# Third expert layer routed in two halves, with 24 results brought among its last rows

### What does this kernel compute?

```python
def _L1_ffn_ref(x, Wr, W1, b1, W2, b2):           # layers 3 and 6, E=8, K=2
    probs = softmax(einsum('bsd,ed->bse', x, Wr))
    topv, topi = jax.lax.top_k(probs, K)
    combine = sum(topv[..., None] * one_hot(topi, E), axis=2)
    def body(acc, params):
        w1, bb1, w2, bb2, ce = params
        h = gelu(einsum('bsd,dh->bsh', x, w1) + bb1)
        y = einsum('bsh,hd->bsd', h, w2) + bb2
        return (acc + ce[..., None] * y, None)
...
x = x + 0.5 * _L0_ffn_ref(_layernorm(x), ...)
x = x + 0.5 * _L1_ffn_ref(_layernorm(x), ...)     # layer 3: changed
x = x + _L1_attn_ref(_layernorm(x), ...)          # the gated layer
x = x + 0.5 * _L1_ffn_ref(_layernorm(x), ...)     # layer 6
```

### What was edited?

Layer 3 becomes a layer in halves like layer 6: 40 pairs of which 24 are pure, gathers up to eight pairs ahead instead of four. Its results 0 to 23, which the gated layer's first three steps use, are brought and added among its pairs 32 to 39, three to a pair. The gated layer no longer brings or adds them. The rows of bias that the gated layer needs (`gau_rows`) are made by GpSimd ahead of the gathers of layer 3 instead of behind them. The logits of layer 3 are laid out by halves. Layer 6 adds 16 results among its pairs 32 to 39 instead of 24 among its pairs 28 to 39, and results lie in sixteen places instead of eight. ScalarE waits for the stores of layer 3 before it writes the first heads over their buffers.

```diff
--- before.py
+++ after.py
@@ -165,7 +165,7 @@
         W = 2 * P
         UNITS = T // P + E
         PURE = T // P // 2 - E // 2
-        PAIRS = dict(moe0=UNITS // 2, moe2=UNITS // 2, moe3=-(-(2 * T // W + E - 1)), moe6=UNITS)
+        PAIRS = dict(moe0=UNITS // 2, moe2=UNITS // 2, moe3=UNITS, moe6=UNITS)
         BODY = 8
         YRING = 4
         TOK = 16
...
@@ -469,13 +469,14 @@
                     early()
             return after(NS - 1)
 
-        def ln_logits(pe, s, router):
+        def ln_logits(pe, s, router, of):
 
             def logits(i):
                 pe.wait_ge(*s.at("copied", i + 1))
                 pe.wait_ge(pr["wc"], 1)
                 for t in range(TPS * i, TPS * (i + 1)):
-                    last = nc.tensor.matmul(bank[6][:, E * t:E * t + E], xnT[:, P * t:P * t + P], router,
+                    at = E * place(of, t)
+                    last = nc.tensor.matmul(bank[6][:, at:at + E], xnT[:, P * t:P * t + P], router,
                                             start=True, stop=True)
                 return last
             return logits
@@ -576,24 +577,24 @@
         GATHERED, YSTORED, BROUGHT = ([[0] for i in range(n)] for n in (BODY, YRING, TOK))
         xdram, ydram = {}, {}
 
-        def tiles_of(stage, t):
-
-            return 1 if stage != "moe3" and t % (UNITS // 2) == UNITS // 2 - 1 else 2
+        def tiles_of(t):
+
+            return 1 if t % (UNITS // 2) == UNITS // 2 - 1 else 2
 
         def gathered_by(s, t):
 
             return gathered[t % BODY], GATHERED[t % BODY][s["index"]] + \
-                sum(16 * tiles_of(s["stage"], u) for u in range(t % BODY, t + 1, BODY))
+                sum(16 * tiles_of(u) for u in range(t % BODY, t + 1, BODY))
 
         def stored_by(s, r, pairs):
 
             return ystored[r], YSTORED[r][s["index"]] + 16 * len(range(r, pairs, YRING))
 
-        for name, k, ring in (("moe0", 1, TOK), ("moe2", 1, TOK), ("moe3", 2, TOK), ("moe6", 2, 2 * QUAD)):
+        for name, k, ring in (("moe0", 1, TOK), ("moe2", 1, TOK), ("moe3", 2, TOK), ("moe6", 2, TOK)):
             xdram[name] = nc.dram_tensor(f"xrows_{name}", [T, k * P], F32 if k == 1 else BF16, kind="Internal").ap()
             ydram[name] = nc.dram_tensor(f"y_{name}", [PAIRS[name] * W, P], F32, kind="Internal").ap()
             for i in range(BODY):
-                GATHERED[i].append(GATHERED[i][-1] + sum(16 * tiles_of(name, t) for t in range(i, PAIRS[name], BODY)))
+                GATHERED[i].append(GATHERED[i][-1] + sum(16 * tiles_of(t) for t in range(i, PAIRS[name], BODY)))
             for i in range(YRING):
                 YSTORED[i].append(YSTORED[i][-1] + 16 * len(range(i, PAIRS[name], YRING)))
             for i in range(TOK):
@@ -607,6 +608,13 @@
                   .rearrange("p (c t) -> p c t", t=PART) for i in range(2)]
         ysb = arena[:, 4096:4096 + YRING * W].rearrange("p (k j n) -> p k j n", k=YRING, j=2)
         ytok = rt[:, 0:8, :].rearrange("p a (k n) -> p (a k) n", n=P)
+        ytok_loop = sb("ytok_loop", [P, 4, P])
+
+        def brought_to(s, n):
+
+            i = n % s["ring"]
+            return ytok_loop[:, i - 12] if s["halves"] == 2 and i >= 12 else ytok[:, i]
+
 
         def moe(stage, ln, index, FC, w1, w2, wr, bias, top2, order, lg=None, halves=1, ahead=4, ring=TOK, back=None, amid=None):
             K, n = (2 if top2 else 1), 2 * PAIRS[stage]
@@ -620,8 +628,8 @@
             s["lg"] = bank[6][:, 0:256] if lg is None else lg
             s.update(ln=ln, FC=FC, w1=w1, w2=w2, wr=wr, bias=bias, top2=top2, index=index, order=order, K=K, tiles=n)
             s.update(stage=stage, halves=halves, ahead=ahead, ring=ring, back=ring if back is None else back, amid=amid or {})
-            s["align"] = W if stage == "moe3" else P
-            s["pure"] = [stage == "moe3" or halves == 2 and t % (UNITS // 2) < PURE for t in range(n // 2)]
+            s["landed"] = {n for ns in s["amid"].values() for n in ns}
+            s["pure"] = [halves == 2 and t % (UNITS // 2) < PURE for t in range(n // 2)]
             s["xdram"], s["ydram"] = xdram[stage], ydram[stage]
             s["pairs"] = n // 2
             o = 0
@@ -642,7 +650,7 @@
             FC, K, tiles = s["FC"], s["K"], s["tiles"]
             router = bank[6]
             if s["ln"] is not None:
-                ln_tensor(pe, s["ln"], ln_logits(pe, s["ln"], s["wr"])).then_inc(s["logits"], 1)
+                ln_tensor(pe, s["ln"], ln_logits(pe, s["ln"], s["wr"], s)).then_inc(s["logits"], 1)
 
             pe.wait_ge(ld["consts"], 16)
             if biases:
...
@@ -1162,13 +1170,15 @@
             if k:
                 dve.wait_ge(*s.at("half", nth + 1))
             at = place(s, t)
-            nc.vector.scalar_tensor_tensor(x[:, t, :], ytok[:, n % ring], small[:, 3 + k, at:at + 1], x[:, t, :],
+            nc.vector.scalar_tensor_tensor(x[:, t, :], brought_to(s, n), small[:, 3 + k, at:at + 1], x[:, t, :],
                                            ALU.mult, ALU.add).then_inc(s["comb" if k == K - 1 else "half"], 1)
 
         def combine(dve, s, quad, next_stats, chain=iter(())):
 
             K = s["K"]
             for n in range(QUAD * K * quad, QUAD * K * (quad + 1)):
+                if n in s["landed"]:
+                    continue
                 combine_one(dve, s, n)
                 if K == 1:
                     some_steps(chain)
...
@@ -1271,11 +1281,12 @@
 
             K, ring, back = s["K"], s["ring"], s["back"]
             t, k, nth = result(s, n)
+            back = ring if n in s["landed"] else back
             if n >= back:
                 pool.wait_ge(*s.at("comb" if k == K - 1 else "half", result(s, n - back)[2] + 1))
             at = place(s, t)
             nc.gpsimd.indirect_dma_start(
-                out=ytok[:, n % ring], out_offset=None,
+                out=brought_to(s, n), out_offset=None,
                 in_=s["ydram"][0:P * UNITS] if s["halves"] == 2 and at < PART else s["ydram"],
                 in_offset=bass.IndirectOffsetOnAxis(ap=slot_i[:, k, at:at + 1], axis=0))\
                 .then_inc(brought[n % ring], 16)
@@ -1690,8 +1701,6 @@
                 pool.wait_ge(au["rows"], n)
 
             pool.wait_ge(au["rb"], 3)
-            for k in range(BODY):
-                pool.wait_ge(gathered[k], GATHERED[k][moe3["index"] + 1])
             done(nc.gpsimd.tensor_copy(rot_hi, rot_f))
             done(nc.gpsimd.tensor_copy(rot_rows[0:32], rot_hi[0:32]))
             done(nc.gpsimd.tensor_tensor(rot_f, rot_f, rot_hi, ALU.subtract))
@@ -1730,7 +1739,8 @@
             results_stored(pool, s, s["pairs"])
             for j in range(NJ):
                 for n in range(2 * QUAD * j, 2 * QUAD * (j + 1)):
-                    bring_one(pool, s, n)
+                    if n not in s["landed"]:
+                        bring_one(pool, s, n)
                 if j >= 7:
                     rows6_pool(pool, j - 7)
             for j in range(NJ - 7, NJ):
@@ -1887,6 +1897,8 @@
                         .then_inc(au[q], 1)
 
             def heads(j):
+                if j == 0:
+                    results_stored(act, moe3, moe3["pairs"])
                 for h in range(2):
                     act.wait_ge(au["qkp"], 2 * j + h + 1)
                     nc.scalar.activation(qk[:, j % 2, 2 * h:2 * h + 2], bank[3 + h][:].rearrange("p (a f) -> p a f", a=2),
@@ -2151,16 +2163,17 @@
         by_steps = [t for j in range(NJ) for t in step_tiles(j)]
 
         ln0 = layernorm(x, xn, [GROUP, GROUP, NT - 2 * GROUP], raw=lambda i: (loaded[TPS * i // GROUP], 16))
-        AMID = UNITS // 2 + 8
+        AMID = UNITS // 2 + 12
         amid = {t: [2 * (t - AMID), 2 * (t - AMID) + 1] for t in range(AMID, UNITS)}
+        first_steps = {t: [3 * (t - AMID), 3 * (t - AMID) + 1, 3 * (t - AMID) + 2] for t in range(AMID, UNITS)}
         moe0 = moe("moe0", ln0, 0, **W0, order=in_order, back=FLIGHT)
         ln1 = layernorm(x, xn, [8, 8, 8, 4, 4], halves=True)
         ln2 = layernorm(x, xn, [24, 8], raw=lambda i: (gl["add"], TPS * (i + 1)))
         moe2 = moe("moe2", ln2, 1, **W0, order=in_order, back=FLIGHT)
         ln3 = layernorm(x, xn, [8, 8, 8, 8], raw=lambda i: moe2.at("comb", TPS * (i + 1)), halves="rows")
-        moe3 = moe("moe3", ln3, 2, **W1, order=by_steps, back=2 * QUAD)
+        moe3 = moe("moe3", ln3, 2, **W1, order=by_steps, halves=2, ahead=BODY, back=2 * QUAD, amid=first_steps)
         by_half = [t for h in range(2) for t in in_order if t % STEPS // HSTEPS == h]
-        moe6 = moe("moe6", None, 3, **W1, order=by_half, lg=lg_row, halves=2, ahead=BODY, ring=2 * QUAD, amid=amid)
+        moe6 = moe("moe6", None, 3, **W1, order=by_half, lg=lg_row, halves=2, ahead=BODY, amid=amid)
         moe6["ready"] = [(l6["lgc"], NJ)]
         stored = sem("stored")
 
@@ -2201,7 +2214,8 @@
             moe_bring_all(pool, moe2)
             gau_select(pool)
             ln_rows_pool(pool, ln3)
-            moe_pool(pool, moe3, gau_rows)
+            gau_rows(pool)
```

(19 more changed lines are left out.)

### What does the profiler show before the change?

One profiled execution on the slowest core, in us unless ns is written; L12 is line 12 of the kernel. 1 busy time (PEld: TensorE's weight loads), 2 busy tenths in 40 slices (PEclk: granted clock), 3 DMA queues, 4 the chain that ended last, 5 costly groups with the idle time before them and its releaser, 6 DMA issues.

```text
span 1021.4 us, 20298 instructions
## 1 busy us (share of the span) xinstructions
PE 650.9 (64%) x5992; PEld 527.0 (52%) x5992; DVE 726.8 (71%) x2283; ACT 525.7 (51%) x1160; POOL 535.9 (52%) x562
## 2 busy tenths in 40 slices
PE   7104972589851189354699991677885289997900
PEld 7004651267750166244599991254655278796600
DVE  6886676989988756579476674799987956464532
ACT  3711433866651033144399991667775078685600
POOL 0005757588200175572577777655312277667675
PEclk9999995799955589655699996799796589998955
DMA  9611331100011034231133441111101024233342
GB/s 297 185 32 39 99 72 53 28 4 2 2 42 41 11 82 93 57 86 45 37 97 94 95 75 52 46 35 34 37 11 40 25 68 90 74 84 76 69 116 74
DMA packets 82502, 66.40 MB, mean 65 GB/s; under 512 B 10665, under 2 KB 74026, under 8 KB 82402
## 3 DMA queue, kind: packets, MB, share of 16 engines
q0 software_dynamic: 13728, 28.02, 12.7%
q1 hardware_dynamic: 68674, 37.09, 12.4%
HBM read 38.99 MB, written 26.08 MB: 64 GB/s over the span
## 4 chain that ended last, share of the span: by engine, by line
PE 30%; DVE 16%; POOL 13%; issue 8%; ACT 4%; DMA 3%; POOLq 0%; DVEq 0%; ACTq 0%
POOL rt L1277 8%; POOL turned L1254 4%; PE bank L734 4%; PE bank L752 4%; PE bank L736 3%; PE bank L755 3%; PE bank L735 3%; PE bank L753 3%; DVE rt L923 2%; DMA turned<-xrows_moe,token 2%; PE bank L718 1%; PE bank L478 1%; PE bank L1787 1%; PE bank L1823 1%; DMA rt<-y_moe,slot_i 1%
## 5 line engine op out<-in xcount | busy, mean ns | idle before, releaser
L1254 POOL DMA_INDIRECT turned<-xrows_moe,token x234 | 249.2, 1065 | 273.8 <-DVE token L1027 203.7
L1277 POOL DMA_INDIRECT rt<-y_moe,slot_i x192 | 190.6, 993 | 113.3 <-issue 52.5
L810 ACT ACTIVATE turned<-bank,b1T 128x256 f32<-128x256 f32 (+1 forms) x372 | 131.4, 444 | 56.5 <-PE bank L736 53.3
L1107 DVE TENSOR_TENSOR turned<-turned 128x1024 bf16<-128x1024 f32 (+1 forms) x119 | 126.8, 1065 | 46.9 <-ACT turned L815 42.0
L752 PE MATMUL bank<-w2h,turned 128*128 x780 | 144.5, 221 | 3.1 <-DVE turned L1107 2.7
L734 PE MATMUL bank<-rt,w1h 128*128 128x128 bf16 (+1 forms) x528 | 136.4, 260 | 13.8 <-DVE rt L1101 6.5
L753 PE MATMUL bank<-w2h,turned 128*128 x780 | 144.7, 221 | 0.0
L735 PE MATMUL bank<-rt,w1h 128*128 128x128 bf16 (+1 forms) x528 | 134.6, 256 | 0.0
L736 PE MATMUL bank<-rt,w1l 128*128 128x128 bf16 (+1 forms) x528 | 134.4, 256 | 0.0
L755 PE MATMUL bank<-w2l,turned 128*128 x780 | 130.2, 220 | 0.0
L1165 DVE SCALAR_TENSOR_TENSOR x<-rt,small,x 128x128 f32<-128x128 f32 x192 | 61.9, 348 | 70.6 <-DMA rt<-y_moe,slot_i 69.8
(11 more groups left out here) (329 smaller groups left out, 1645.2 us busy)
## 6 DMA issues: line engine op xcount, KB each, us to landing
y_moe<-arena SPq DMA_DIRECT2D x119, 128.0 KB
xrows_moe<-xn SPq DMA_DIRECT2D x8, 512.0 KB, 3.2
turned<-xrows_moe,token POOLq DMA_INDIRECT x234
rt<-y_moe,slot_i POOLq DMA_INDIRECT x192, 2.5
x<-in_x SPq DMA_DIRECT2D x4, 512.0 KB, 6.1
arena<-in_w SPq DMA_DIRECT2D x1, 2048.0 KB, 9.4
xn<-in_w SPq DMA_DIRECT2D x8, 256.0 KB, 4.8
xrows_moe<-arena SPq DMA_DIRECT2D x4, 512.0 KB, 3.3
```

Of the source, the lines that this page charges most:

```text
L810: last = nc.scalar.activation(s["h32"][:, t % 2, o:o + width], bank[1 + 2 * (t % 2) + u // 2][:, at:at + width], ACT.Gelu, bias=b1T[:, ds( ...
L1107: nc.vector.tensor_tensor(s["hl16"][:, k % 4], s["h32"][:, r], s["hh"][:, k % 4], ALU.subtract)\
L1254: nc.gpsimd.indirect_dma_start(out=s["xs"][:, 2 * (t % BODY) + j], out_offset=None, in_=s["xdram"], in_offset=bass.IndirectOffsetOnAxis(ap ...
L1277: nc.gpsimd.indirect_dma_start(out=ytok[:, n % ring], out_offset=None, in_=s["ydram"][0:P * UNITS] if s["halves"] == 2 and at < PART else ...
```

### How fast was the old version?

| | |
|---|---|
| time, median of 3 runs | 1023.36 us (1020.88 to 1200.87) |
| the profiled execution | 1023.19 us, span 1021.4 us, mean granted clock 0.815 |
| busy: PE (TensorE matmul) | 650.9 us (64%) |
| busy: DVE (VectorE) | 726.8 us (71%) |
| busy: ACT (ScalarE) | 525.7 us (51%) |
| busy: POOL (GpSimd) | 535.9 us (52%) |
| gathers of token rows (L1254), POOL | 234, 1065 ns each |
| results brought (L1277), POOL | 192, 993 ns each |

### What was expected?

The prediction took TensorE as the limit in the third expert layer. Its terms, 27.7 + 4 - 2 - 17 - 6 = +6.7 us from 1023.4, were shaded to 1028 us, range 1016 to 1038.

### What happened to the run time?

Run time stayed within half a per cent, up by 0.41%.

| | before | changed |
|---|---|---|
| time, median of 37 runs each | 1023.56 us | 1027.94 us (1022.41 to 1032.29) |
| ratio to before | | 1.0041, 95% interval 1.0027 to 1.0055 |
| the profiled execution | 1023.19 us, span 1021.4 us | 1027.0 us, span 1025.1 us |
| mean granted clock | 0.815 | 0.835 |
| busy PE, DVE | 650.9, 726.8 us | 659.1, 735.7 us |

A forecast was written before the change was run, and what follows sets the result against it.

The forecast's parts named there:

- The pairs: Third expert layer: halves take 73.3 + 70 us against 115.6, +27.7 us, plus +4 for results among its last pairs.
- The gated layer's start: From layer 3's last store to the first copied heads: 37.1 us falls to about 20, -17 us.
- The routing: Third layer's routing: smaller tables compared by halves, GpSimd making bias rows beside it, -2 us, a guess without rows.
- The last layer: Last expert layer: 16 results instead of 24, sixteen places instead of eight; second half falls from 76 to 70, -6 us.
- the end (+0.6): Tail of the last expert layer: stays as it is, with 32 results behind the last store.
- The prediction's way to the other side: Third and gated layers: GpSimd's lead hides all results, gated layer starts 25 us sooner, about 1014 us; no separate chance.
- the 4 us: Last 8 pairs of layer 3: 24 results make five indirect DMAs per pair, mostly hidden by GpSimd's lead, +4 us.

### Why was the prediction right?

The time was forecast at 1028 us and is 1027.94 us; slower, within 2%, by 0.4% (ratio 1.0041, interval 1.0027 to 1.0055). Point by point:

**The main cause.** Splitting the third expert layer in halves costs more than the early start of the gated layer and the better end of the last layer give. From the first Gelu to the last bias add its pairs take 145.3 us instead of 115.1. It had 39 pairs of one expert, and has 40: 24 of one expert, 14 with an expert for each tile (mixed), 2 of a single tile. In a mixed pair each up product of 256 columns becomes two of 128, which makes 52 matmuls instead of 40, and the down products, though as many as before, start further apart: TensorE needs 4.4 us for such a pair instead of 2.84. Which part of it comes from what wasn't separated. That these pairs are the cost was shown on seven of the fourteen: without early results, computing them as one-expert pairs made the layer 10.8 us shorter from the first to the last of ScalarE's casts (one for each pair) and the kernel 1.4% faster. With the early results (the 24 brought among the last eight pairs) put behind the last store again the kernel with halves took 1040.97 us, ratio 1.0183. With the last layer's part alone it took 1011.33 us, ratio 0.9906. The difference of these two ratios, 2.8% or 28 us, is what the halves alone cost, the slower routing included. The trace agrees: +23.3 us in the pairs and +3.9 in the routing.

**The pairs, +31.7 forecast, +30.1 measured.** The prediction took the last layer, which already ran in this form, as its measure: 73.3 us for the first half, 70 for an undisturbed second half, and 4 for the early results, against 115.6 before. The mechanism was right, and two sizes were off against each other. Without early results the halves took 72.8 and 65.6 us, so the layer by halves costs 23.3 us and not 27.7: the second half was put 4.4 too high. With them the second half took 70.8 us, so they cost 5.2, of which 4.4 between the casts of the last eight pairs (32.3 us against 27.8); 1.6 more came in the first half, among its first three pairs, with no cause shown.

**The gated layer's start, -17 forecast, -18.0 measured.** From the last bias add to the first copied heads pass 19.0 us instead of 37.0, and 37.6 again with the results put back, though the bias rows stayed early. The bias rows, then, aren't what made the start quicker, the early results are. The chain that is left (statistics, turning, values, heads) is what the prediction named.

**The routing, -2 forecast, +3.9 measured.** This step failed. The prediction took smaller tables as the main thing and GpSimd's bias rows beside them as harmless, without a row. The tables did get shorter: from them to the first Gelu pass 20.6 us instead of 26.0. But GpSimd's seven operations between 469 and 479 us held VectorE up: operations of 128x16 elements took 1 us, and the stretch ahead of the tables 22.2 us, against 13.0 in the kernel before, 15.2 for the same code in the last layer and 15.8 with the bias rows moved behind the gathers. So routing by halves adds 2.8 us ahead of the tables, and the bias rows 6.4, which the prediction had at nothing. Without them the routing took 2.3 us less than before up to the first Gelu (36.7 against 38.9), close to the forecast -2. Moved there, the same operations stretched VectorE's work at the end of the pairs (three additions 3.17 us instead of 0.86) and took 3.6 of the 6.4 us back: 1023.98 us, ratio 1.0020, whose interval overlaps the changed kernel's. The Trainium skill, SBUF — State Buffer, Who interferes with whom, says that VectorE's second pair of ports is GpSimd's too, that a VectorE operation with two SBUF inputs contends with a GpSimd one that reads SBUF, and that with a VectorE operation in a two-port mode whoever issues first has the pair for its whole instruction while the other fully blocks. By that rule, the trace agrees: the long operations read SBUF and end within 0.3 us of a GpSimd operation that was under way, whatever their own size, and the ones that read PSUM took 0.17 us. In which mode each ran, no run here shows.

**The last layer, -6 forecast, -9.1 measured.** The mechanism was right and a term mis-sized: the prediction let the second half before end with a result at 971.90, 76.1 us after the first half's last store. But the results that wait for the last store begin at 975.80, 80.0 us after it. The 70 us that it gave the undisturbed half were near: 71.2 now, from the first half's last bias add at 907.71 to 978.86. With this part alone the layer's casts spanned 133.4 us instead of 144.0, and the kernel took 1011.33 us. Why it needs both parts was not forecast: with the later start but eight places the pairs gained 8.4 us and the end lost 9.9, as results had to wait for older ones to be added (1022.80 us, ratio 1.0007).

**What the sum owes to chance.** The gated layer took 2.7 us less from its first heads to the last layer's routing, and the program up to the third layer 1.2 us less. Neither is part of the change. The profiled execution of the kernel before is the odd one: this stretch of the gated layer took 132.3 us there and 128.0 to 130.1 in all seven others, also where that layer was unchanged. With only the last layer changed (sixteen places) the heads spanned 102.5 us (653.25 to 755.71), against 106.4 before (654.00 to 760.36) and 103.6 after. The granted clock differs there, as the windows of the kernel before and of the one with only the last layer changed show (the clock is the third number from the end):

```profile
700.00:740.00 40.00, 32.81 (x161) 22.05 (x160) 37.87 (x139) 29.75 (x67) 17.47 (x17) 0.79 0.14 37
```

```profile
699.00:740.00 41.00, 29.99 (x174) 19.34 (x173) 40.36 (x148) 33.22 (x75) 16.84 (x16) 1.00 0.13 35
```

That the clock is the cause wasn't tested. The program up to the third layer, the same code in every run, took 461.3 to 465.0 us. The errors of the routing (+5.9), the last layer (-3.1), the pairs (-1.6), the start (-1.0), these two (-3.9) and the end (+0.6) leave -3 of the forecast sum, which the prediction had shaded by 2. The number was closer than its terms deserve. The prediction's way to the other side, all results hidden and a start 25 us sooner, doesn't give its 1014 us by the prediction's own terms either: without the 4 us and with 25 in place of 17 they sum to about 1018.

### What carries over to other kernels?

Price a block that is split for an earlier start by its form where the kernel already runs it: here each mixed pair costs about 1.5 us more (10.8 us for seven), and the split (28 us) ate all that the earlier start gave. Measure the form where nothing disturbs it: the second half was put at 70 us and is 65.6. When work is brought in among others, count the issues of the engine that brings it against the pace of the stage (7.9 against 4.4 us a pair) and start where the stage is slow and the lead is large; enough places are then needed for it to run ahead at the end. Elementwise work on GpSimd isn't free beside VectorE: look for a place where VectorE waits anyway. Moved here from the routing to the end of the pairs, it met VectorE's additions and cost 3.6 of the 6.4 us that it had given.

### What did the runs show of the hardware?

A GpSimd copy or subtraction of 1 to 2.4 us held up VectorE operations from SBUF to SBUF that started while it ran, until its end: a 128x16 operation took 1.05 us instead of 0.17, two of 128x8 2.16 us together instead of 0.24. One that started just before a GpSimd operation wasn't held up: a 128x16 operation at 473.68, ahead of GpSimd's at 473.79, took 0.16 us. Nor were the three of this size that read PSUM while a GpSimd subtraction ran: 0.17 us each. And taking work from TensorE can lengthen the same stage later: with seven pairs of the first half 8.6 us shorter, the last eight pairs took 7.7 us longer, since GpSimd, which issues one indirect DMA every 1.25 us at best (1013.24 and 1014.49 in the kernel before), had lost its lead. A pair of tiles with an expert each took TensorE about 4.4 us instead of 2.84 at the full granted clock: its up products 2.3 us instead of 1.3 as 24 matmuls of 128 columns in place of 12 of 256, its down products 1.9 instead of 1.3 with the same 24 matmuls.
